# Gated attention and expert block: another setup order, staging layout and value-half write

**Trace summary.** How to read it: one execution, slowest core, us unless ns; L and a number is a source line. 1 busy time by engine, 2 the same in 40 slices (tenths; PEclk the granted TensorE clock), 3 DMA queues, 4 the chain that set the end, 5 groups by cost and what they waited for, 6 DMA issues and landing times.

```text
span 333.9 us, 6565 instructions
## 1 busy us (share of the span) xinstructions
PE 214.9 (64%) x2234; PEld 147.8 (44%) x2234; DVE 221.3 (66%) x518; ACT 194.4 (58%) x362; POOL 139.1 (42%) x147
## 2 busy tenths in 40 slices
PE   0217772879697796396261004899999999999400
PEld 0205451547475564284151002566666666666300
DVE  0875776587868888839777001677777777777336
ACT  1222743678878979554611000788888888888421
POOL 8892000054455436400777773133344433333402
PEclk9999997876967859555555555999999999999955
DMA  5604647406534322000112311211111111100074
GB/s 135 157 22 166 162 140 201 156 1 162 140 102 105 98 94 97 0 2 2 41 55 72 96 48 51 62 47 49 43 48 50 45 44 49 53 22 26 2 248 130
DMA packets 38260, 26.90 MB, mean 81 GB/s; under 512 B 16318, under 2 KB 35140, under 8 KB 38228
## 3 DMA queue, kind: packets, MB, share of 16 engines
q1 hardware_dynamic: 33168, 15.89, 17.4%
q0 software_dynamic: 4192, 10.51, 9.6%
q10 hardware_dynamic: 868, 0.08, 0.2%
HBM read 17.07 MB, written 9.85 MB: 81 GB/s over the span
## 4 chain that ended last, share of the span: by engine, by line
PE 28%; DVE 20%; ACT 17%; DMA 11%; POOL 9%; issue 9%; SPq 3%; ACTq 1%; POOLq 0%; DVEq 0%
PE bank L698 22%; POOL routed L497 9%; DVE QE L1198 4%; DVE QE L1188 4%; ACT QE L661 4%; PE bank L910 4%; ACT QE L657 3%; DMA KS<-parts 3%; DMA parts<-QKX 3%; ACT P L624 3%; DVE ve L959 2%; DMA VB<-expert_out 2%; DMA wr_sb<-in_L_ffn_Wr_dram 2%; DVE C L1206 2%; SPq L356 1%
## 5 line engine op out<-in xcount | busy, mean ns | idle before, releaser
L510 POOL DMA_INDIRECT expert_out<-QE,XG x39 | 40.8, 1046 | 73.1 <-DVE QE L1194 70.2
L698 PE MATMUL bank<-WE,XGT 128*128 x234 | 58.1, 385 | 0.9 <-DVE XGT L1179 0.9
L665 ACT ACTIVATE QE<-bank 128x512 f16<-128x512 f16 x78 | 45.8, 589 | 7.1 <-PE bank L910 7.0
L657 ACT ACTIVATE QE<-bank 128x512 f32<-128x512 f32 x39 | 23.3, 597 | 37.7 <-PE bank L698 36.1
L1123 DVE TENSOR_TENSOR PL<-P,PH 128x512 f16<-128x512 f32 x32 | 28.1, 882 | 17.0 <-ACT PH L626 16.6
L1198 DVE TENSOR_TENSOR QE<-QE 128x512 f16<-128x512 f32 x39 | 27.0, 693 | 8.9 <-ACT QE L661 7.7
L460 POOL TENSOR_TENSOR WE<-WS,WE 128x1024 f16<-128x1024 f32 x8 | 17.1, 2138 | 37.3 <-ACT WE L599 37.3
L698 PE MATMUL bank<-WE,QE 128*128 x312 | 32.1, 246 | 0.7 <-DVE QE L1194 0.7
L1188 DVE TENSOR_TENSOR QE<-QE,bank 128x512 f32<-128x512 f32 x39 | 26.8, 687 | 8.7 <-ACT QE L657 8.6
L698 PEld LDWEIGHTS bank<-WE,XGT 128*128 128x128 f16 x234 | 21.6, 99 | 20.6 <-issue 2.4
L1179 DVE COPY XGT<-bank 128x256 f16<-128x256 f16 x39 | 11.4, 292 | 27.1 <-PE bank L880 27.1
(11 more groups left out here) (173 smaller groups left out, 499.0 us busy)
## 6 DMA issues: line engine op xcount, KB each, us to landing
parts<-QKX SPq DMA_DIRECT2D x24, 128.0 KB, 2.3
XG<-routed SPq DMA_DIRECT2D x39, 64.5 KB, 1.8
WS<-in_L_ffn_Wg_dram POOLq DMA_DIRECT2D x8, 256.0 KB, 3.0
WS<-in_L_ffn_Wu_dram POOLq DMA_DIRECT2D x8, 256.0 KB, 3.1
WS<-in_L_ffn_Wd_dram POOLq DMA_DIRECT2D x8, 256.0 KB, 3.9
KS<-parts SPq DMA_DIRECT2D x4, 512.0 KB
VB<-expert_out SPq DMA_DIRECT2D x4, 512.0 KB, 5.2
QE<-parts SPq DMA_DIRECT2D x16, 96.0 KB
```

The costliest lines, as they stand in the source:

```text
L510: pool.indirect_dma_start(out=expert_out[:, :], out_offset=bass.IndirectOffsetOnAxis(ap=XG[:, u, 2 * D:XW].bitcast(I32), axis=0), in_=YS[: ...
L657: act.activation(SG[:, s % 2, :], bank[s % 2][:, :], ACT.Silu).then_inc(s_silu, 1)
L665: return act.activation(HT[:, p, k, :], bank[4 + p][:, :].bitcast(F16)[:, H * k:H * k + H], ACT.Copy)
L698: return pe.matmul(o, a, b, start=start, stop=stop, skip_group_check=True)
```

**Old kernel.**

| | us |
|---|---|
| median of 3 runs (332.87 to 336.96) | 335.44 |
| the profiled execution | 335.65 |
| its span in the trace | 333.9 |
| busy: TensorE / VectorE / ScalarE / GpSimd | 214.9 / 221.3 / 194.4 / 139.1 |

**Computes.**

```python
def attn(q_in, kv_in):                       # 16 heads, head size 8
    q = split(q_in @ wq.T + bq) * 8 ** -0.5
    k = split(kv_in @ wk.T + bk)
    v = split(kv_in @ wv.T + bv)
    p = softmax(where(band, q @ k.T, min))   # causal inside the 64 tokens
    return (p @ v) @ wo.T + bo

x = x + tanh(g_xattn) * attn(layernorm(x), ctx)
y = layernorm(x)
gates = softmax of the 2 largest of y @ Wr + br
x = x + tanh(g_ffn) * sum_e gates[e] * (silu(y @ Wg[e]) * (y @ Wu[e])) @ Wd[e]
```

**Patch.** The setup: tokens are loaded in pairs (x and context of a quarter) with quarter 0 between the weights, and the one semaphore for all small loads becomes five. The normalisation of quarter 0 is computed first and alone, the other three behind it; the inverse square root is taken on VectorE by an integer estimate and three Newton steps, without ScalarE's Ln and Exp (also in the attention and after it). Query and key biases are loaded as columns. The output bias is computed, and added to X, at the attention's first tiles. GpSimd zeroes half 0 of `QE` first (in the place of `VB`) and half 1 last, in 8 pieces.

The staging: `parts` is laid out by output row group, each write covers 32 outer rows of 4, there are seven writes a quarter in place of six, started as each half is ready; `QK` has a buffer for each quarter. The value halves: each of the two writes covers all 128 partitions and multiplies by a column that is 1 for the tokens it keeps and 0 for the others, so `VB` needs no zeroing.

```diff
-        parts = dram("parts", [NQ, 6, P, 512], F16)
+        parts = dram("parts", [NQ, 2, 4, 4, 32, 512], F16)
-        QKX = sb("QKX", [P, 2 * K * 4 * XW], F16)
+        QKX = sb("QKX", [P, NQ, K * 4 * XW], F16)
...
         @block.sync
-            for n, w in enumerate((wq, wk, wv, wo)):
-                sp.dma_start(w_nat[:, n, :], w).then_inc(s_weights, 16)
-            (x of quarters 0 to 3, then ctx of quarters 0 to 3)
+            for n, w in enumerate((wq, wk, wv)):
+                sp.dma_start(w_nat[:, n, :], w).then_inc(s_w3, 16)
+                if n == 0:
+                    load_tokens(0)
+            load_tokens(1)
+            sp.dma_start(w_nat[:, 3, :], wo).then_inc(s_wo, 16)
+            for t in (2, 3):
+                load_tokens(t)
+            def rows_of(q, n, c):
+                return parts[q, n, :, c].rearrange("r p k -> p r k")
             def write_parts(q):
-                par = q % 2
-                sp.wait_ge(s_lo, 3 * q + 2)
-                for c, (q_half, k_half) in enumerate(((0, 0), (0, 1), (1, 0))):
-                    for n, half in enumerate((q_half, k_half)):
-                        sp.dma_start(parts[q, 3 * (1 - n) + c], QK[:, par, n, half, :]).then_inc(s_parts[par], 16)
+                sp.wait_ge(s_hi, 3 * q + 1)
+                for c in (2, 3):
+                    sp.dma_start(rows_of(q, 1, c), QK[:, q, 1, 0, :]).then_inc(s_parts[q], 16)
+                sp.wait_ge(s_hi, 3 * q + 2)
+                sp.dma_start(rows_of(q, 0, 0), QK[:, q, 0, 0, :]).then_inc(s_parts[q], 16)
+                for n in (1, 0):
+                    sp.wait_ge(s_lo, 3 * q + 2 - n)
+                    for half in (0, 1):
+                        sp.dma_start(rows_of(q, n, half + 1 - n), QK[:, q, n, half, :]).then_inc(s_parts[q], 16)
             def load_stack(q):
-                sp.wait_ge(s_parts[v], 96 * (q // 2 + 1))
+                sp.wait_ge(s_parts[q], 112)
...
         @block.gpsimd
-            pool.memset(VB[:, :, :, :].rearrange("p t h w -> p (t h w)").bitcast(F32), 0.0)
+            pool.memset(halves[0], 0.0).then_inc(s_zeros[0], 1)
-            for v in (0, 1):
-                pool.memset(QE[:, v]..., 0.0).then_inc(s_zeros[v], 1)
+            for piece in range(8):
+                last = pool.memset(halves[1][:, 512 * piece:512 * piece + 512], 0.0)
+            last.then_inc(s_zeros[1], 1)
...
         @block.scalar
-            rsqrt(s_var, 1, s_rs, slice(0, NT))
-            act.wait_ge(s_bias, 1)
             for t in range(NQ):
-                if t >= 2:
-                    act.wait_ge(s_parts[par], 96)
-                act.activation(QK[:, par, 1, 0, :], bank[4 + par][:, :], ACT.Identity, bias=b_col[:, 1:2])
+                act.activation(QK[:, t, 1, 0, :], bank[4 + par][:, :], ACT.Identity, bias=b_col[:, 1:2])
                 for b in (0, 1):
-                    rows = slice(64 * b, 64 * b + 64)
-                    v = act.activation(VB[rows, 4 * t:4 * t + 4, :, 9 * b:9 * b + 8], bank[6 + par][rows, :]..., ACT.Copy)
+                    v = act.activation(VB[:, 4 * t:4 * t + 4, :, 9 * b:9 * b + 8], bank[6 + par][:, :]..., ACT.Copy,
+                                       scale=half_b[:, b:b + 1])
...
         @block.tensor
-            pe.wait_ge(s_weights, 16 * N_W)
-            (four weights, woP and the bias rows turned; bvb @ woT; wait for s_bias)
+            pe.wait_ge(s_w3, 16 * 3)
+            for n in range(3):
+                pe.transpose(bank[2 + n][:, 0:P], w_nat[:, n, :], ident[:, :]).then_inc(s_wt, 1)
...
         @block.vector
-            (woP, bias rows, bvb; statistics of all four quarters; Ln and Exp on ScalarE; scale; apply 0 and 1)
+            dve.wait_ge(s_x[0], 16)
+            norm_stats(X, 0)
+            norm_scale(tiles((0,)))
+            norm_apply(XN[:, 0, :, :], X, 0, s_xn)
+            (ones of VB from half_b, b_col scaled, woP, bvb)
+            for q in (1, 2, 3):
+                dve.wait_ge(s_x[q], 16)
+                norm_stats(X, q)
+            norm_scale(tiles((1, 2, 3)))
+            norm_apply(XN[:, 1, :, :], X, 1, s_xn)
             def norm_scale(ts):
+                step(dve.tensor_scalar(r0.bitcast(I32), ve.bitcast(I32), 1, None, ALU.logical_shift_right))
+                dve.tensor_scalar(ve, ve, -0.5, None, ALU.mult)
+                step(dve.tensor_scalar(r0.bitcast(I32), r0.bitcast(I32), -1.0, float(0x5f3759df), ALU.mult, ALU.add))
+                for y, z in ((r0, r1), (r1, r0), (r0, nt)):
+                    step(y2 = y * y); step(y2 = y2 * ve); step(z = (y2 + 1.5) * y)
             low(2)
-            step(dve.tensor_scalar(bias_row[:, :], bias_row[:, :], tg[:, 0:1], None, ALU.mult))
-            step(dve.tensor_tensor(X[:, :, :], X[:, :, :], bias_row..., ALU.add))
             low(3)
...
             def follow(t):
+                if t == 1:
+                    (bias_row = bank[7] + bo_b, times tg; X += bias_row)
```

More of the change, by code:

```diff
@@ L148, in flamingo_gated_block @@
         ve = sb("ve", [P, NT], F32)
-        lnv = sb("lnv", [P, NT], F32)
+        r1 = sb("r1", [P, NT], F32)
+        y2 = sb("y2", [P, NT], F32)
         r0 = sb("r0", [P, NT], F32)
@@ L156, in flamingo_gated_block @@
         XN2T = cT
-        XHLa = sb("XHL", [P, 2, K, 4, XW], F16)
-        XHLb = QKX[:, :].rearrange("p (a k t w) -> p a k t w", a=2, k=K, t=4)
-        XHL = [XHLa[:, 0], XHLa[:, 1], XHLb[:, 0], XHLb[:, 1]]
+        XHLv = QKX[:, :, :].rearrange("p q (k t w) -> p q k t w", k=K, t=4)
+        XHL = [XHLv[:, q] for q in range(NQ)]
         lg = sb("lg", [P, NT, E], F32)
@@ L209, in down_half @@
             return w.rearrange("p (h k n) -> p k h n", h=HC, k=2)[:, k]
-        parts_k = parts[:, 0:4].rearrange("t c (d r g) k -> t r (c d) (g k)", r=4, g=4)
-        parts_q = parts[:, 3:6].rearrange("t c (d r g) k -> t r (c d) g k", r=4, g=4)
-        s_weights = sem("s_weights")
+        s_w3 = sem("s_w3")
+        s_gates = sem("s_gates")
+        s_bqk = sem("s_bqk")
+        s_wo = sem("s_wo")
+        s_wr = sem("s_wr")
         s_x = [sem(f"s_x_in{i}") for i in range(NQ)]
@@ L219, in flamingo_gated_block @@
         s_consts = sem("s_consts")
+        s_halves = sem("s_halves")
+        s_vones = sem("s_vones")
+        s_bscale = sem("s_bscale")
         s_ids = sem("s_ids")
@@ L239, in flamingo_gated_block @@
         s_lo = sem("s_lo")
-        s_parts = [sem("s_parts0"), sem("s_parts1")]
+        s_parts = [sem(f"s_parts{i}") for i in range(NQ)]
         s_stack = [sem("s_stack0"), sem("s_stack1")]
@@ L335, in _, with load_tokens @@
         def _(sp):
-            for n, w in enumerate((wq, wk, wv, wo)):
-                sp.dma_start(w_nat[:, n, :], w).then_inc(s_weights, 16)
-            for t in range(NQ):
+            def load_tokens(t):
                 sp.dma_start(X[:, 4 * t:4 * t + 4, :], x_t[:, 4 * t:4 * t + 4, :]).then_inc(s_x[t], 16)
-            for t in range(NQ):
                 sp.dma_start(C[:, 4 * t:4 * t + 4, :], c_t[:, 4 * t:4 * t + 4, :]).then_inc(s_c[t], 16)
-            def write_parts(q):
-                par = q % 2
-                sp.wait_ge(s_lo, 3 * q + 2)
-                for c, (q_half, k_half) in enumerate(((0, 0), (0, 1), (1, 0))):
-                    for n, half in enumerate((q_half, k_half)):
-                        sp.dma_start(parts[q, 3 * (1 - n) + c], QK[:, par, n, half, :]).then_inc(s_parts[par], 16)
+            for n, w in enumerate((wq, wk, wv)):
+                sp.dma_start(w_nat[:, n, :], w).then_inc(s_w3, 16)
+                if n == 0:
+                    load_tokens(0)
@@ L360, in _ @@
+                sp.dma_start(KS[:, v, :, :].rearrange("p g t -> p (g t)"),
+                             parts[q, 1].rearrange("r c (d g) t -> (r c d) (g t)", g=4)).then_inc(s_stack[v], 16)
             for q in (0, 1):
@@ L418, in _ @@
             diagonal(ident)
-            pool.memset(VB[:, :, :, :].rearrange("p t h w -> p (t h w)").bitcast(F32), 0.0)
+            halves = [QE[:, v].rearrange("p g s r t -> p (g s r t)").bitcast(F32) for v in (0, 1)]
+            pool.memset(halves[0], 0.0).then_inc(s_zeros[0], 1)
             pool.memset(ident16[:, :], 0.0)
@@ L479, in _ @@
             load_expert(pool, 1, 1)
-            for p_ in (0, 1):
-                pool.wait_ge(s_parts[p_], 2 * 96)
             ids = Chain(pool, s_ids)
             for q in range(NQ):
+                pool.wait_ge(s_parts[q], 112)
                 ids(pool.iota(XHL[q][:, :, :, 2 * D:XW].bitcast(I32).rearrange("p k t o -> p k (t o)"),
@@ L529, in _ @@
             step = Chain(act, s_act)
[L530 to L543, removed]
-                   .then_inc(s_wev, 1)
@@ L545, in _ @@
[L545 to L556, removed]
@@ L558, in _ @@
-            rsqrt(s_var, 1, s_rs, slice(0, NT))
-            act.wait_ge(s_bias, 1)
+            for n, g in enumerate((g_xattn, g_ffn)):
+                act.dma_start(gx[:, n:n + 1], g.partition_broadcast(P)).then_inc(s_gates, 16)
+            for n, b in enumerate((bq, bk)):
```

(131 more changed lines are left out.)

26 lines of the change are left out of this document (6 added, 20 removed).

**Outcome.**

| | before, us | after, us |
|---|---|---|
| median | 335.14 (4 runs) | 326.99 (4 runs, 325.72 to 328.18) |
| the profiled execution | 335.65 | 325.72 |
| its span | 333.9 | 323.9 |

A forecast was written before the change was run, and what follows sets the result against it. The prediction took the setup to bound the kernel up to 54.5 us, where VectorE starts the attention. Its terms, 335.4 - 15.5 (earlier start) + 1 (attention), gave 321 us, range 314 to 328.

The forecast's parts named there:

- the 2.3 us of X plus bias: Setup: adding the output bias to X, 2.3 us, moves from the setup into attention tile 1, where it is paid again.
- Three waits in the setup: Setup: VectorE's 6.3 us beside GpSimd's zeroing, ScalarE's 4.45 us for staging writes, and 2.3 us of X plus bias go.
- The first: Setup: VectorE's tiny operation, 6.3 us beside GpSimd's zeroing, is freed; quarter 0 no longer waits for all quarters' statistics.
- The 4.45 us wait for the staging writes: Setup, quarter 3: ScalarE's 4.45 us wait goes, as QK has a buffer for each quarter.
- The start near 39 us: End of setup: quarters follow at 5 us, so VectorE starts the attention near 39 instead of 54.5 us, 15.5 us gained.
- quarter 0's last split half at 21 us: Setup: normalised quarter 0 near 11 us, its last split half near 21, behind the other quarters' statistics and scale.
- stack 0 would be there near 37 us: Setup: after 4 us of writes and landing and 11 us of stack issue and landing, stack 0 is there near 37.
- Attention at most 1 us worse, rest untouched: Attention: perhaps 2.5 us go, some 4 us come in partly on the path; at most 1 us lost, later stages hardly touched.
- The sum: Whole kernel: 335.4 us before, less 15.5 gained in the setup, plus 1 lost in the attention, gives 321.
- The way to slower: Staging: seven strided writes drain slower, each stack late, 6 us lost per quarter, 344 us; slower by over 2%: chance 0.03.

**Why the prediction was right on the direction and 6 us too low.**

**The main cause.** The kernel got 8.2 us faster (335.14 to 326.99) because VectorE starts the attention 11.5 us earlier, at 43.0 instead of 54.5 us. Measured by putting one thing back at a time, the shares of the time by the medians are: GpSimd's zeroing out of VectorE's way 5.6 us (332.59 us with the old zeroing), the staging layout with its earlier writes 3.9 us (330.86 us with the old staging), the buffer of its own for each quarter 1.3 us (328.29 us with the wait put back, 2.8 us at the attention's start, the rest not resolved). Against them stands the root moved to VectorE in the attention and behind it, which costs 2.2 us (324.8 us without it). They make 5.6 + 3.9 + 1.3 - 2.2 = 8.6 us. By the ratios to the kernel before that ran beside each they are 6.5, 3.6, 0.8 and -4.9 us, 6.0 in all, so that the first sum meets the gain is in part luck; that the zeroing is worth more than the staging, and both more than the buffer, holds either way; the sizes are known to some 1 to 3 us. Not put back alone were the new order of the loads with its five semaphores (VectorE's first statistics began at 7.0 instead of 11.9 us), the integer root in the setup, and the 2.3 us of X plus bias taken out of the setup.

**Three waits in the setup.** The prediction named them: VectorE held by GpSimd's zeroing (with quarter 0 behind all statistics), ScalarE held by the staging writes, and X plus bias. The first, a tiny VectorE operation held for 6.3 us beside GpSimd's zeroing, was right and the largest. The prediction took moving the zeroing and cutting it in pieces for alike, and they are not: in pieces but at the old place the kernel before took 336.48 us against 336.71 and the operation was still held for 6.8 us. Half of the zeroing now runs in the first 5 us, while VectorE waits for its data (in the slot of VB's zeroing, which the value-half writes under the 0/1 column make needless; they themselves take 1.44 us a quarter on ScalarE where 1.37 stood). The other half, in 8 pieces, still lies beside VectorE's work but held it little (1.5 us for four operations that take 1.1 elsewhere); what those pieces are worth over one whole fill at that place was not measured alone. The last part of that step, quarter 0 ahead of the others, was worth nothing: with all statistics first the kernel took 326.88 us, since quarter 1 was then ready only 1 us later.

**The 4.45 us wait for the staging writes** goes, as predicted: the last quarter's keys are written at 38.1 instead of 50.15 us. Put back, it moves the start by 2.8 us.

**The start near 39 us.** This is the term that was mis-sized: the attention starts at 43.0, 4 us late. The prediction had quarter 0's last split half at 21 us; it is done at 26.4 us. VectorE normalised quarter 0 between 12.7 and 14.2 us rather than by 11, then spent 1.5 us on copies beside the remaining zeroing and 1.7 us idle with nothing in the profile to release it, and only from 17.7 us on computed the other quarters' statistics, their scale and quarter 1 (ready at 25.1). From there on the quarters did follow at 5 us. That stack 0 would be there near 37 us came true by two misses: its reads began at 29.8 us instead of 25, and the last packet of the keys landed at 37.3, after 7.5 us instead of 11.

**Attention at most 1 us worse, rest untouched.** The attention was 0.8 us shorter in the profiled executions, less than the spread of 103.7 to 106.6 us over four traces with the same attention code. Two things stand against each other in it: VectorE was busy for 86.6 us in place of 81.1 (the prediction counted some 4 us more), and TensorE's granted clock averaged 0.78 in place of 0.70, which it did not count; what the clock gave is not separated. By places the terms were larger than 0.8 and cancelled: X plus bias, moved into it, cost 1.5 us of the lead by the end of tile 1; the stack reads gave 2 us back near tile 5, where TensorE had waited 2.0 us for the keys before; tile 9 to 11, with table loads gone and the integer root come in, took 13.5 instead of 13.0 us. The prediction then took what follows as fixed. It was not: GpSimd's 16 routing writes of the first batch take 20 us, and before the change the second batch's positions came 1 us ahead of their end. The longer root made them 2.0 us later against the first batch's, and 1.4 us of waiting appeared. The experts gave back another 1.0 us (130.6 us against 129.6); in three other traces with the same expert code they took 130.0 to 130.1, so about half of it is this execution's own, and why is open.

**The sum** was 335.4 - 15.5 + 1 = 321. With the measured terms of the profiled execution it is 333.9 - 11.5 - 0.8 + 1.4 + 1.0 = 324.0, the span's 323.9; this execution is the shortest of its four, the others lie up to 2.5 us above it, hence the median of 327. It lay inside the range of 314 to 328, near its end.

**The way to slower** was that the seven new writes a quarter make every stack late. The opposite holds: the four writes left after the last half take 4.1 us from first issue to landing where six took 4.25, and the read behind them is faster. The prediction took that read as unchanged at 11 us; with the old layout in the changed kernel TensorE waits 1.6 us for stack 0 and 2.8 us for stack 3, and the time is 330.86 us. The gain of the layout lies in the read of the keys: at stack 2 it moved at 250 to 420 GB/s where it had moved at 75 to 100, and it took 2.0 to 3.2 us over the four stacks where it had taken 6.5 to 7.5. The prediction had no term for it.

**What to carry to other kernels.**

A long GpSimd fill beside short VectorE operations on the path can cost the whole fill (here 6.3 us), so put it where VectorE has nothing to do; making it pieces is no cure by itself. For a DMA, look at the outermost dimension of both sides next to the busy share of the 16 DMA engines: a share stuck at two tenths went here with an outermost dimension of 4. Before calling a stage behind the path untouched, look for the slack of its second input: a wait that is 1 us from appearing is paid as soon as its producer gets longer.

**What the runs showed of the hardware.**

VectorE's `ve` operation stood beside GpSimd's memsets for 6.3 us (two of 3.5 us) and for 6.8 us (16 of 0.53 us), and ended within 0.03 us of the last of them both times; the two small operations behind it in VectorE's order ended with it. In the changed kernel, however, VectorE got in between the 8 pieces, at 1.5 us for four operations that take 1.1 us elsewhere, and one piece took 1.73 us where the median is 0.57: there each engine held the other. With the old zeroing put back into the changed kernel VectorE got in between the two memsets: an operation begun at 13.45 us ended at 17.06, and the first memset at 16.98. The Trainium skill says in "SBUF — State Buffer", section "Who interferes with whom", that the two share a port pair, which a VectorE copy, cast or tensor_scalar can need: the instruction that issues first holds it to its end while the other blocks. The 1.73 us piece and the operation that ended with the first memset agree with it; the two memsets and the 16 pieces that never let VectorE in for 6.3 and 6.8 us do not, and why is open.

A read of 512 KB whose outermost dimension is 4 ran, where nothing else moved, at 75 to 100 GB/s and some two tenths of the DMA engines' time; with the same 4 KB runs and an outermost dimension of 128 it ran at 250 to 420 GB/s and seven to nine tenths.
